# Earlier weighing in the node stage, PSUM tiles and another order in the four steps

## The edit

In the node stage, `weigh` of chunk b = 1 moves from part 4 to part 3, and that of b = 0 from part 0 to part 7 of the iteration before; `cen2` moves from part 3 to part 4, and SP's store of the first stage's second rows moves ahead of the stores of `cen2`. In the steps, the messages lie in two PSUM tiles `p_m`, z and candidate are written over `p_z` and `p_i`; the biased transforms go to SBUF (`wb`), from where `choose` takes them; `p_w` becomes one tile, and `p_t` also takes what `p_o` took. PE's, ACT's and DVE's orders within an iteration change: above all, `update` of chunk j-2 stands ahead of the scan of chunk j-1 on DVE, and the biases 2 and 3 stand on both sides of the sigmoids and the tanh on ACT.

```diff
--- before.py
+++ after.py
@@ -680,13 +680,12 @@
...
                     store_f0_turned(window(j, -1), 1)
+                store_rows(one, FIRST, 0, 1)
                 if live(n2, NI):
...
                     sp.dma_start(table_rows(m.h3, n2), both(cen2[:])).then_inc(s_h2s, 16)
-                store_rows(one, FIRST, 0, 1)
-                if live(n2, NI):
                     sp.wait_ge(s_xo, n2 + 1)
...
@@ -1097,12 +1096,13 @@
...
                     dve.wait_ge(s_x2, 2 * i + 2)
-                    Chain(dve, s_ch2, i).then(nc.vector.tensor_reduce(st2[:, 0], xb[:], AX.X, ALU.add))
+                    nc.vector.tensor_reduce(st2[:, 0], xb[:], AX.X, ALU.add).then_inc(s_ch2, 1)
+                if q == 4:
+                    dve.wait_ge(s_ch2, i + 1)
                     if not is_below(i, 1):
...
                                                    op0=ALU.mult, op1=ALU.add).then_inc(s_cen2, 1)
-                if q == 4:
                     if not is_below(i, 1):
...
@@ -1173,12 +1173,15 @@
...
                             variance_x1(window(j, b - 1))
-                            weigh(window(j, b), b)
                         if q % 4 == 1:
...
                             sum_second_half(window(j, b), b)
+                        if q == 3:
+                            weigh(window(j, 1), 1)
+                    if q == 7 and (summing or is_last(j, TURN)):
+                        weigh(window(j, 2), 0)
 
...
@@ -1194,21 +1197,19 @@
...
         mask = sb("mask", [P, 2, 4, L], U8)
-        msg = sb("msg", [P, 2, L])
+        wb = sb("wb", [P, 3, L])
         aT = sb("aT", [P, 2, L])
...
         rg = sb("rg", [P, L])
-        zg = sb("zg", [P, L])
         pre = sb("pre", [P, L])
-        cand = sb("cand", [P, L])
         dif = sb("dif", [P, L])
...
         p_t = ps("p_t")
-        p_w = [ps(f"p_w{k}") for k in range(2)]
+        p_m = [ps(f"p_m{h}") for h in range(2)]
+        p_w = ps("p_w")
         p_r, p_z, p_n, p_i = ps("p_r"), ps("p_z"), ps("p_n"), ps("p_i")
-        p_o = ps("p_o")
         if last:
...
@@ -1275,56 +1276,61 @@
...
                 h = q % 2
+                f, agg = fT[:, 1 - h], aT[:, 1 - h]
                 if live(j, C):
                     pe.wait_ge(s_g[q], arrived(j, q, 8))
-                    if not is_below(j, 1):
-                        pe.wait_ge(s_gt, j)
+                    if not is_below(j, 3):
+                        pe.wait_ge(s_rows, j - 2)
                     settle(pe, s_tick)
...
                 if live(j - 1, C):
-                    f = fT[:, 1 - h]
                     pe.wait_ge(s_fl[1 - h], landed(j - 1, 1 - h, 1))
...
                         pe.wait_ge(s_pre, 2 * (j - 2) + 1)
-                        pe.wait_ge(s_z, j - 1)
                     pe.matmul(p_r[:], lhsT=m.wT[:, HR, :], rhs=f, start=True, stop=False)
                     pe.matmul(p_n[:], lhsT=m.wT[:, HN, :], rhs=f, start=True, stop=True)
+                if live(j, C):
+                    pe.wait_ge(s_gt, j + 1)
+                    if not is_below(j, 2):
+                        pe.wait_ge(s_scan, 4 * (j - 1))
+                    pe.matmul(p_m[h][:], lhsT=m.wT[:, WK, :], rhs=gT[:, h], start=True, stop=True).then_inc(s_w, 1)
+                    transform(j, h, 1)
+                if live(j - 1, C):
+                    if not is_below(j - 1, 1):
+                        pe.wait_ge(s_dif, 2 * (j - 1))
                     pe.matmul(p_z[:], lhsT=m.wT[:, HZ, :], rhs=f, start=True, stop=False)
-                if live(j, C):
-                    pe.wait_ge(s_gt, j + 1)
-                    for k in range(2):
-                        transform(j, h, k)
-                if live(j - 1, C):
-                    pe.wait_ge(s_scan, 4 * j)
-                    pe.matmul(p_r[:], lhsT=m.wT[:, IR, :], rhs=aT[:, 1 - h], start=False, stop=True).then_inc(s_gates, 1)
-                    if not is_below(j - 1, 1):
-                        pe.wait_ge(s_pre, 2 * (j - 1))
-                    pe.matmul(p_i[:], lhsT=m.wT[:, IN, :], rhs=aT[:, 1 - h], start=True, stop=True).then_inc(s_gates, 1)
-                    pe.matmul(p_z[:], lhsT=m.wT[:, IZ, :], rhs=aT[:, 1 - h], start=False, stop=True).then_inc(s_gates, 1)
-                if live(j, C):
-                    for k in range(2, 4):
-                        transform(j, h, k)
                 if live(j - 2, C):
                     pe.wait_ge(s_f, j - 1)
-                    if not is_below(j - 2, 1):
+                    if live(j, C):
+                        pe.wait_ge(s_gt, j + 1)
+                    elif is_last(j - 2, C):
                         pe.wait_ge(s_rows, j - 2)
...
                         for k in range(4):
-                            mm = pe.matmul(p_o[:, k * P:(k + 1) * P], lhsT=fn[:, h, k * P:(k + 1) * P], rhs=m.center[:], start=True, stop=True)
+                            mm = pe.matmul(p_t[:, k * P:(k + 1) * P], lhsT=fn[:, h, k * P:(k + 1) * P], rhs=m.center[:], start=True, stop=True)
                     else:
-                        mm = turn(pe, p_o, fn[:, h], m.ident[:])
+                        mm = turn(pe, p_t, fn[:, h], m.ident[:])
                     mm.then_inc(s_o, 1)
+                if live(j, C):
+                    transform(j, h, 2)
+                if live(j - 1, C):
+                    pe.wait_ge(s_scan, 4 * j)
+                    pe.matmul(p_r[:], lhsT=m.wT[:, IR, :], rhs=agg, start=False, stop=True).then_inc(s_gates, 1)
+                    if not is_below(j - 1, 1):
+                        pe.wait_ge(s_f, j - 1)
+                    pe.matmul(p_i[:], lhsT=m.wT[:, IN, :], rhs=agg, start=True, stop=True).then_inc(s_gates, 1)
+                    pe.matmul(p_z[:], lhsT=m.wT[:, IZ, :], rhs=agg, start=False, stop=True).then_inc(s_gates, 1)
+                if live(j, C):
+                    transform(j, h, 3)
 
             def transform(c, h, k):
-                if k == 2:
-                    pe.wait_ge(s_wb, 4 * c + 1)
-                elif k == 3:
-                    pe.wait_ge(s_sel, 3 * c + 1)
+                if k > 1:
+                    pe.wait_ge(s_wb, 4 * c + k)
                 elif not is_below(c, 1):
-                    pe.wait_ge(s_sel, 3 * (c - 1) + 2 + k)
-                pe.matmul(p_w[k % 2][:], lhsT=m.wT[:, WK + k, :], rhs=gT[:, h], start=True, stop=True).then_inc(s_w, 1)
+                    pe.wait_ge(s_wb, 4 * c)
+                pe.matmul(p_w[:], lhsT=m.wT[:, WK + k, :], rhs=gT[:, h], start=True, stop=True).then_inc(s_w, 1)
 
...
@@ -1338,36 +1344,32 @@
...
                     act.wait_ge(s_w, 4 * j + 1)
-                    if not is_below(j, 2):
-                        act.wait_ge(s_scan, 4 * (j - 1))
-                    nc.scalar.activation(msg[:, h], p_w[0][:], ACT.Identity, bias=m.bias[:, B_K:B_K + 1]).then_inc(s_wb, 1)
+                    nc.scalar.activation(p_m[h][:], p_m[h][:], ACT.Identity, bias=m.bias[:, B_K:B_K + 1]).then_inc(s_wb, 1)
                     with_bias(j, 1)
+                if live(j - 2, C):
+                    act.wait_ge(s_o, j - 1)
+                    if not is_below(j - 2, 2):
+                        act.wait_ge(s_rs[h], landed(j - 4, h, 1))
+                    nc.scalar.copy(rows[:, h].rearrange("p j d -> p (j d)"), p_t[:]).then_inc(s_rows, 1)
+                if live(j, C):
+                    with_bias(j, 2)
                 if live(j - 1, C):
...
                     act.wait_ge(s_gates, 3 * (j - 1) + 3)
-                    if not is_below(j - 1, 1):
-                        act.wait_ge(s_dif, 2 * (j - 1))
-                    nc.scalar.activation(zg[:], p_z[:], ACT.Sigmoid, bias=m.bias[:, B_Z:B_Z + 1]).then_inc(s_z, 1)
-                if live(j - 1, C):
+                    nc.scalar.activation(p_z[:], p_z[:], ACT.Sigmoid, bias=m.bias[:, B_Z:B_Z + 1]).then_inc(s_z, 1)
                     act.wait_ge(s_pre, 2 * j)
-                    if not is_below(j - 1, 1):
-                        act.wait_ge(s_f, j - 1)
-                    nc.scalar.activation(cand[:], pre[:], ACT.Tanh, bias=m.bias[:, B_IN:B_IN + 1]).then_inc(s_cand, 1)
-                if live(j, C):
-                    with_bias(j, 2)
+                    nc.scalar.activation(p_i[:], pre[:], ACT.Tanh, bias=m.bias[:, B_IN:B_IN + 1]).then_inc(s_cand, 1)
+                if live(j, C):
                     with_bias(j, 3)
-                if live(j - 2, C):
-                    act.wait_ge(s_o, j - 1)
-                    if not is_below(j - 2, 2):
-                        act.wait_ge(s_rs[h], landed(j - 4, h, 1))
-                    nc.scalar.copy(rows[:, h].rearrange("p j d -> p (j d)"), p_o[:]).then_inc(s_rows, 1)
 
...
                 act.wait_ge(s_w, 4 * c + k + 1)
-                nc.scalar.activation(p_w[k % 2][:], p_w[k % 2][:], ACT.Identity, bias=m.bias[:, B_K + k:B_K + k + 1]).then_inc(s_wb, 1)
+                if not is_below(c, 1):
+                    act.wait_ge(s_sel, 3 * (c - 1) + k)
```

(17 more changed lines are left out.)

2 lines of the change are left out of this document (1 added, 1 removed).

## The program it belongs to

```python
h = relu(layernorm(x));  x = x + segment_sum(h[src] * edge_weight, dst)      # layer 0
h = relu(layernorm(x));  f = h                                               # layer 1
for step in range(4):
    t = einsum('nd,khd->knh', f, W) + b          # four edge types
    a = segment_sum(t[etypes, src], dst)
    r = sigmoid(a Wir + f Whr + br); z = sigmoid(a Wiz + f Whz + bz)
    n = tanh(a Win + bin + r * (f Whn + bhn))
    f = (1 - z) * n + z * f
x = x + f
# layers 2 and 3: typed messages, then attention; the change does not touch them
```

## Where the time went without the edit

| what | us |
|---|---|
| median of three runs | 6384.15 (6382.94 to 6387.39) |
| the profiled execution's own time | 6383.35 |
| its span, first to last instruction | 6381.6 |
| node iterations without the sum, 435 to 1265: PE, DVE, ACT, POOL busy of 830 | 756, 741, 584, 632 |
| node iterations with the sum, 1500 to 2150: the same of 650 | 464, 513, 375, 230 |
| step 0, 2349 to 2936: the same of 587 | 492, 418, 275, 437 |
| step 3, 4110 to 4690: the same of 580 | 515, 445, 277, 427 |
| layers 2 and 3, from 4690 | 1692 |

### One profiled run, no edit

The page is one execution under the profiler, slowest core; times in us unless marked ns, Lnnn a source line. Parts: engine busy times, 40 slices in busy tenths (PEclk is TensorE's granted clock), DMA queues, the critical chain, the costliest instruction groups (busy, mean ns, idle before and its releaser), DMA issues. The chain is left out here.

```text
span 6381.6 us, 69884 instructions
## 1 busy us (share of the span) xinstructions
PE 4155.5 (65%) x13088; PEld 2080.0 (33%) x13088; DVE 4363.9 (68%) x6372; ACT 2705.3 (42%) x4451; POOL 4263.5 (67%) x3977
## 2 busy tenths in 40 slices
PE   0019999876776758887888788799978871012221
PEld 0004444433333324443444344344434430001110
DVE  3768999977778757776777677688856655455432
ACT  0347777655555524443444444445533331111000
POOL 2887777743333357776776777677767767774777
PEclk9999999989999969999999899899989995555555
DMA  2886655444444444443433343345445552222331
GB/s 71 290 267 213 211 184 181 163 135 147 149 139 150 143 122 115 115 116 94 115 115 111 99 115 113 99 138 139 139 116 143 144 137 70 70 73 85 106 94 58
DMA packets 701773, 843.22 MB, mean 132 GB/s; under 512 B 183377, under 2 KB 339524, under 8 KB 701646
## 3 DMA queue, kind: packets, MB, share of 16 engines
q1 hardware_dynamic: 554684, 715.49, 34.4%
q0 software_dynamic: 129360, 125.36, 9.8%
q10 hardware_dynamic: 17602, 1.05, 0.2%
HBM read 420.11 MB, written 425.30 MB: 132 GB/s over the span
## 5 line engine op out<-in xcount | busy, mean ns | idle before, releaser
L385 POOL DMA_INDIRECT step_g<-f_rows,lab_i x1568 | 1739.7, 1110 | 591.4 <-issue 476.5
L774 POOL DMA_INDIRECT nd_g<-h_and_label,src_i x392 | 408.6, 1042 | 658.6 <-DVE sgn_t L1118 547.8
L1425 DVE COPY_PREDICATED step_msg<-step_mask,step_p_w 128x512 f32<-128x512 uint8 x588 | 427.9, 728 | 528.1 <-ACT step_p_w L1370 497.4
L1327 PE MATMUL step_p_w<-step_gT,wT 128*128 128x512 f32 x1568 | 747.1, 599 | 3.9 <-ACT step_gT L1339 2.7
L750 POOL DMA_INDIRECT nd_xg<-in_x,dst_i x392 | 449.0, 1145 | 236.1 <-issue 119.1
L1979 POOL DMA_INDIRECT out<-attend_o,last_i x392 | 406.9, 1038 | 177.6 <-issue 119.1
L385 POOL DMA_INDIRECT logits_g<-h_rows,lab_i x392 | 412.9, 1053 | 153.0 <-issue 119.1
L385 POOL DMA_INDIRECT typed_g<-h_rows,lab_i x392 | 406.9, 1038 | 154.4 <-issue 119.2
L765 POOL DMA_INDIRECT h_and_label<-slot,lab_at x392 | 408.1, 1041 | 134.1 <-issue 131.3
L1069 DVE SCALAR_TENSOR_TENSOR nd_pre<-nd_p_n,bias,nd_rg 128x512 f32<-128x512 f32 x392 | 293.4, 748 | 207.5 <-PE nd_p_n L812 129.1
L1327 PEld LDWEIGHTS step_p_w<-step_gT,wT 128*128 128x128 f32 x1568 | 301.8, 193 | 391.7 <-issue 369.8
(11 more groups left out here) (273 smaller groups left out, 9868.3 us busy)
## 6 DMA issues: line engine op xcount, KB each, us to landing
f_rows<-nd_ro SPq DMA_DIRECT2D x294, 256.0 KB, 2.2
h_rows<-nd_cen SPq DMA_DIRECT2D x98, 512.0 KB, 3.7
step_mask<-masks SPq DMA_DIRECT2D x392, 128.0 KB
step_fT<-f_turned SPq DMA_DIRECT2D x196, 256.0 KB
f_turned<-step_fn SPq DMA_DIRECT2D x147, 256.0 KB, 2.0
f_rows<-step_rows SPq DMA_DIRECT2D x147, 256.0 KB
h_and_label<-nd_hx SPq DMA_DIRECT2D x49, 528.0 KB
f_rows<-nd_h SPq DMA_DIRECT2D x49, 512.0 KB, 3.1
```

The costliest lines, as they stand in the source:

```text
L385: nc.gpsimd.indirect_dma_start(out=g[:, c % RING, j, :], out_offset=None, in_=table, in_offset=bass.IndirectOffsetOnAxis(ap=idx[:, 8 * c + ...
L774: nc.gpsimd.indirect_dma_start(out=g[:, c % 2, j, :], out_offset=None, in_=m.ht, in_offset=bass.IndirectOffsetOnAxis(ap=m.src_i[:, 8 * c + ...
L1327: pe.matmul(p_w[k % 2][:], lhsT=m.wT[:, WK + k, :], rhs=gT[:, h], start=True, stop=True).then_inc(s_w, 1)
L1425: nc.vector.copy_predicated(msg[:, h], mask[:, h, k], p_w[k % 2][:]).then_inc(s_sel, 1)
```

## A guess before measuring

POOL's gathers were taken to set the pace of steps 0 to 2. 6383.35 - 65 (steps) - 40 (weighing) + 13 (late load) = 6291, forecast 6292 us; range 6235 to 6365, the forecast's own 6241 to 6340.

## Measured

Change in run time: -1.4%.

| kernel | median us | ratio to before, 95% interval |
|---|---|---|
| before, four runs beside it | 6384.15 (6382.94 to 6387.39) | 1 |
| changed, four runs | 6295.42 (6282.17 to 6302.72) | 0.9858 [0.9839, 0.9876] |

The forecast was 6292. The profiled execution is the shortest of the four, 6282.17 with a span of 6280.4. Measured from the memset that opens a stage to the next stage's, the node stage went from 2227.8 to 2192.6 us and the four steps together from 2344.4 to 2278.8. The runs of the changed kernel lie 20 us apart, those of before 4; the experiments explain that too.

What follows compares the result with a forecast made beforehand.

Steps and rivals of the forecast that it cites:

- steps 0 to 2, scans: Steps 0 to 2: pace falls from 11.39, 11.37 and 11.48 to about 10.85 us a chunk, 81 us gained.
- step 3, scans: Step 3: a fourth update operation on the loop makes chunks 11.55 us against 11.21, 16 us lost.
- weighing: Node iterations with the sum: weighing moved ahead shortens DVE's two waits, 20 iterations at 2.0 us, 40 us gained.
- `cen2` and the load: Node stage: cen2's stores closer ahead delay the load of xb, 20 us less 6.5 to spare, 13 lost.
- the loop: Steps: PE, ACT and DVE from scan through gates, choice 3 and update to the next scan, 10.85 us a chunk.
- The stretch by choices: Steps: choices with mask and wb both in SBUF stretch POOL's gathers by 0.45 us a chunk above 10.4.
- The first rival: Steps: gathers still set the pace of steps 0 to 2, stretched by choices as before; 6373 us, chance 10 in 100.
- the chain: Node stage: ACT's variance, square root, table load and sigmoid end DVE's wait, 2.9 us where 4.93 stood.
- The row sums that I named as the sign: Node iterations with the sum: row sums 45.7 us apart would show the forecast right; before, 47.65.
- what I had named as a sign of being wrong: Node stage: DVE waiting for xb in most early iterations, by over 1 us.
- The slower rival: Steps: each choice stretches a gather by a scan's 0.52, 11.96 us a chunk in all four; 6472 us, chance 8 in 100.
- The late load as a rival: Node stage: late load of xb takes back the weighing's gain, 72 us lost in place of 13; 6351 us, chance 16 in 100.

Runs made afterwards that it cites:

- s_only: The kernel before with the new steps alone, node stage as before: 6317.82 us, 0.9894 of before.
- n1: The changed kernel with cen2 back in part 3 and its stores in their old place: 6280.97 us, 0.9835 of before.
- c_psum: The changed kernel with choices reading the messages' own PSUM tile in place of wb; profile only: gathers 996 ns, scans 10.74 us apart.
- n2: The changed kernel with SyncE issuing the store of xo and the load of xb ahead of cen2's two stores: 6289.47 us, 0.9850 of before.
- g7_after: The changed kernel with seven of a chunk's eight gathers in the steps; profile only: scans 10.75 us apart in step 0, 11.48 in step 3.
- s_sbuf: The changed kernel with z and candidate in SBUF tiles again; profile only: scans 10.76, 10.93 and 10.92 us apart in steps 0 to 2.
- mix: The changed kernel with cen2 and its stores in their old place in iterations without the sum only: 6271.04 us, 0.9825 of before.
- xo_one: n2 with xo made from xb and a constant zero, one SBUF operand in place of two: 6267.77 us, 0.9826 of before.

## Looking back

### Why the prediction was right, and where only by luck

| term | forecast | measured |
|---|---|---|
| steps 0 to 2, scans | 81 gained | 47 x (0.64 + 0.61 + 0.73) = 93 gained |
| step 3, scans | 16 lost | 47 x 0.27 = 13 lost |
| starts of the steps, from memset to the scans' main row | not counted | 160.3 - 145.9 = 14 lost |
| steps together | 65 gained | 2344.4 - 2278.8 = 66; s_only 66 |
| weighing | 40 gained | 37 (s_only to n1) |
| `cen2` and the load | 13 lost | 14.5 lost (n1 to changed): 24 lost, 10 gained |

**The steps.** The mechanism held: the loop took over, with the members and nearly the durations named. It was taken 0.1 us too long, 10.85 for 10.75, since update and scan start closer than I summed. Against it stands a term that I had missed. In step 0 the first scan of the main row begins 2352.9 - 2312.2 = 40.7 us behind the step's memset, before 2383.7 - 2347.3 = 36.4, and the four such starts lose the 14 us. Two things come together there. With `p_w` as one tile, the transforms of the first chunk go one behind another. ACT at the start of step 0:

```profile
2331.44 0.69 ACT L1372 ACTIVATE step_wb<-step_p_w,bias 128x512 f32<-128x512 f32 x1 [1.04 <-PE step_p_w L1333]
2334.29 0.69 ACT L1372 ACTIVATE step_wb<-step_p_w,bias 128x512 f32<-128x512 f32 x1 [2.17 <-PE step_p_w L1333]
2337.14 0.69 ACT L1372 ACTIVATE step_wb<-step_p_w,bias 128x512 f32<-128x512 f32 x1 [2.17 <-PE step_p_w L1333]
```

The biases of types 1, 2 and 3 follow 2.85 us apart, the last two behind 2.17 us of waiting for PE. "`p_w` as one tile is free again in time" held in the running loop only. And the granted clock is low for longer. Before, it rises from 0.50 to 1.00 some 19 to 21 us behind the memset, in the changed kernel 27 to 28 us behind it. The same code shows both: here is the changed kernel's step 0 from 23 to 28 us behind the memset, then s_only's step 1 over the same stretch (columns as above) and its last bias:

```profile
2335.00:2340.00 5.00, 4.97 (x9) 2.55 (x10) 2.63 (x4) 1.27 (x2) 3.78 (x5) 0.50 0.09 20
...
2925.00:2930.00 5.00, 3.52 (x12) 1.75 (x12) 3.55 (x6) 1.27 (x2) 3.78 (x5) 1.00 0.11 24
...
2925.40 0.69 ACT L1369 ACTIVATE step_wb<-step_p_w,bias 128x512 f32<-128x512 f32 x1 [1.22 <-PE step_p_w L1330]
```

There the biases are 1.90 apart and the main row begins at 37.8 us. Of the steps 0 to 2 that run this code with all eight gathers, those with the early rise begin their main row at 37.5 to 39.1 us, those with the late one at 39.2 to 41.0, before's at 35.4 to 37.1. So each of the two is about half of the loss. That the single tile is the first half is read from the biases; no run has the new order with two tiles. The gain in the scans and the loss at the starts cancel.

**The gathers.** The stretch by choices was put at 0.45 a chunk on top of 10.4; c_psum shows 10.75 - 10.4 = 0.35. The rule from the Trainium skill, GPSIMD Engine Reference, § 1 Specifications, that instructions with two SBUF inputs contend with GpSimd, agrees with this (996 and 1040 ns) and with n2's scatter of 1.97, under an operation with two SBUF inputs. The first rival falls with g7_after, though with little room: gathers and loop are level.

**PSUM operands** cost nothing, as taken: the update's three operations with a PSUM operand are 0.68 to 0.69 us, with SBUF operands 0.69.

**The weighing.** 37 for 40, and the chain is the one named: PE's wait goes, ACT's root, table and sigmoid remain. But the sum is met by luck. I had counted 20 like iterations at 2.0 us. Row sum by row sum, the 15 regular iterations take 47.8 us in s_only and 46.5 in n1, 1.3 less each and 20 in all; the other 18 us come from the two iterations ahead of them (94.8 to 89.4 us) and the four behind (167.6 to 154.4), which I hadn't looked at. The row sums that I named as the sign, 45.7 apart, are 46.5 in those 15 iterations with the weighing's move alone, and 45.9 with that of `cen2` added (the row shown above).

**The late load.** Here the net was right and its parts were not. 20 less 6.5 was to be lost; the runs show about 24 lost in the iterations without the sum and 10 gained in those with it, which I hadn't counted. And what I had named as a sign of being wrong is there: in all 26 iterations up to the first weighing DVE waits over 1 us for `xb`. The wait was forecast for DVE alone. It is PE's idling too, and the falls of the granted clock that follow come on top: an iteration with one is 3.0 us above before's, one without 0.7, and of the two neighbours shown above, whose pauses are alike (2.02 and 2.15 us), the one with the fall is 1.8 longer. Four profiles have the changed node stage: changed, g7_after, s_sbuf and c_psum. They have 5, 9, 2 and 9 such iterations, and the 26 take 768.7, 778.0, 757.7 and 776.4 us in all (before 739.4, mix 740.9). This 20 us of difference between kernels with the same node stage is as large as the changed kernel's from run to run, so it can explain that, beside the two paces of the steps; of the changed kernel itself only one run has a profile. The mean of these four node stages is 2200.9, 27 under before's, and 27 was the forecast (40 - 13). I had also taken POOL's arrival at the first gather as fixed; n2 shows that it depends on where `cen2` and `xo` stand.

**The slower rival** did not come near: choices stretch the gathers by 0.35 a chunk in place of its 1.56. **The late load as a rival**, with 72 us lost, over-rated what the loads cost, even with the clock: 24 us.

### What to carry to other kernels

Before you call a limit, ask how far behind it the next one stands: here loop (10.75) and gathers (10.72 to 10.9) were level, and the pace changes from step to step. A move that is good in one phase can be bad in another; where the phases are separate code, give each its own place, as mix does. And price a late load by what stands idle behind it, not by the wait alone.

### What the runs showed of the hardware

A load that was late for DVE left PE idle, and the granted clock could fall behind that: in the changed kernel, behind 2.15 us of idling, it stood at 0.50 for 3.4 us, and that iteration took 31.40 us where its neighbour, with 2.02 us of idling and no fall, took 29.60. Idling of 2.81 us in another iteration had no fall behind it. At the start of a step the same code got the full clock some 19 us behind the memset in one step and 28 us in another.

A scatter that POOL began while `cen2` or `xo` was running on DVE ended 0.84 to 0.85 us behind the end of that operation, in all 18 cases of n2 and all 19 of xo_one; undisturbed it takes 0.97. So its price depends on the moment: 1.97 us when it began 0.10 behind the start of an `xo` of 1.22 us, 1.65 when it began 0.42 behind the start of `cen2`, 1.43 behind the start of xo_one's `xo` of 0.69. With `xo` right behind `cen2` the first sets the moment for the second: in n2, whose iterations are regular, it was the same in 14 of 15 iterations; in the changed kernel, whose iterations vary, six scatters in the same stretch met `xo` this way.
